# Layer-norm normalising on POOL, and expert weights split with other engines and fewer operations

## The edit

Layer norm: VectorE's two normalisings (`normed`, `xh`) are gone. POOL computes minus the mean beside the variance plus epsilon, raises it to -0.5, and then normalises itself, (x - mean) * rstd, in one tensor_scalar. In POOL's program `rstd_2` now stands behind `xh_low`.

Weights: ScalarE writes the high parts of W1 and W2 straight from the unscaled stage with the scale folded in, and scales only W1's first 128 rows in place, for POOL, which now does only that low part. The low parts of W1's mixed rows and of W2 move to VectorE with the scale folded in (`split` twice in its program). The copy of W1's 64 tail rows into the BIAS block moves from ScalarE to a DMA in SBUF, issued before the next W1 load.

```diff
@@ -164,6 +164,7 @@
         minus_row = sb("minus_row", [128, 1], F32)
         stat = sb("stat", [128, 2, 2, 6], F32)
         mv = sb("mv", [128, 2, 2, 2], F32)
+        minus_mean = sb("minus_mean", [128, 2, 2], F32)
         rstd = sb("rstd", [128, 2, 2], F32)
         minus_half = sb("minus_half", [128, 1], F32)
         mx = sb("mx", [128, 2, NH], F32)
@@ -227,9 +228,9 @@
         away_ready = sem("away_ready")
         bias_ready = sem("bias_ready")
         w1_scaled = sem("w1_scaled")
-        w2_scaled = sem("w2_scaled")
+        tail_copied = sem("tail_copied")
+        w1_mix_lo = sem("w1_mix_lo")
         w1_hi = sem("w1_hi")
-        w1_low0 = sem("w1_low0")
         w1_zeroed = sem("w1_zeroed")
         b1_parked = sem("b1_parked")
         b1_stored = sem("b1_stored")
@@ -286,9 +287,9 @@
                        ("keep_queries", 1), ("keep_xhT", 7), ("exponentials", 3), ("xh_high", 6), ("split", 0),
                        ("keep_normedT", 0), ("weightsT_0", 3))
         DVE_PROGRAM = (("statistics_1", 0), ("keep_values_1", 1), ("weightsT_1", 4),
-                       ("residual", 5), ("xh", 6), ("normed", 0), ("head_blocks", 1), ("add_bias", 2),
-                       ("normalise", 4), ("keep_logits", 7), ("row_max", 2))
-        POOL_PROGRAM = (("rstd_1", 0), ("softmax_shift", 3), ("split", 0), ("rstd_2", 5), ("xh_low", 6),
+                       ("residual", 5), ("split", 0), ("head_blocks", 1), ("add_bias", 2),
+                       ("normalise", 4), ("keep_logits", 7), ("row_max", 2), ("split", 0))
+        POOL_PROGRAM = (("rstd_1", 0), ("softmax_shift", 3), ("split", 0), ("xh_low", 6), ("rstd_2", 5),
                         ("split", 0))
         STEPS = NT + 1 + max(lag for program in (PE_PROGRAM, ACT_PROGRAM, DVE_PROGRAM, POOL_PROGRAM)
                              for _, lag in program)
@@ -375,6 +376,8 @@
                 if e >= 1:
                     sp.wait_ge(w1_hi, 2 * e)
                     sp.wait_ge(w1_lo, 2 * e)
+                    sp.wait_ge(w1_mix_lo, 2 * e)
+                    sp.dma_start(w1s[0:LC, e - 1, BIAS, :], w1s[0:LC, e - 1, MIX, :]).then_inc(tail_copied, 16)
                 packed(w1stage, W1[e], w1_loaded)
                 if e >= 1:
                     sp.wait_ge(w2_hi, 2 * e)
@@ -395,6 +398,7 @@
             sp.wait_ge(xs_zeroed, 16)
             sp.wait_ge(b1_stored, 16 * 2)
             sp.wait_ge(w1_loaded, 16 * 3 * NE)
+            sp.wait_ge(tail_copied, 16 * (NE - 1))
             sp.wait_ge(w2_loaded, 16 * NE)
 
         @block.gpsimd
@@ -444,22 +448,33 @@
                 pool.tensor_tensor(s, s, mx[:, t % 2, :].unsqueeze(2).to_broadcast([128, NH, L]),
                                    ALU.subtract).then_inc(s_sub, 1)
 
+            def normed(out, t, ln):
+                return pool.tensor_scalar(out[:, :], x2[:, t, :], minus_mean[:, ln, t % 2:t % 2 + 1],
+                                          rstd[:, ln, t % 2:t % 2 + 1], ALU.add, ALU.mult)
+
             def inverse_deviation(t, ln, eps, ready, shifted, done):
                 r = rstd[:, ln, t % 2:t % 2 + 1]
                 pool.wait_ge(ready, t + 1)
                 pool.tensor_scalar(r, mv[:, ln, t % 2, 1:2], eps, None, ALU.add).then_inc(shifted, 1)
-                pool.wait_ge(shifted, t + 1)
+                pool.tensor_scalar(minus_mean[:, ln, t % 2:t % 2 + 1], mv[:, ln, t % 2, 0:1], -1.0, None, ALU.mult
+                                   ).then_inc(shifted, 1)
+                pool.wait_ge(shifted, 2 * t + 2)
                 pool.tensor_tensor(r, r, minus_half[:, :], ALU.pow).then_inc(done, 1)
 
             def rstd_1(t):
-                if t >= 2:
-                    pool.wait_ge(xn_ready, t - 1)
                 inverse_deviation(t, 0, 1e-6, mv1, rstd1a, rstd1)
+                pool.wait_ge(rstd1, t + 1)
+                if t >= 1:
+                    pool.wait_ge(xnT_mm, t)
+                normed(xn, t, 0).then_inc(xn_ready, 1)
 
             def rstd_2(t):
-                if t >= 2:
-                    pool.wait_ge(xh_ready, t - 1)
                 inverse_deviation(t, 1, 1e-5, mv2, rstd2a, rstd2)
+                pool.wait_ge(rstd2, t + 1)
+                if t >= 1:
+                    pool.wait_ge(xh_hi, t)
+                    pool.wait_ge(xh_lo, t)
+                normed(xhf, t, 1).then_inc(xh_ready, 1)
 
             def xh_low(t):
                 pool.wait_ge(xh_hi, t + 1)
@@ -468,20 +483,10 @@
 
             def split_low(e, k):
                 if k < 2:
-                    pool.wait_ge(w1_hi, 2 * e + k + 1)
+                    pool.wait_ge(w1_scaled, 2 * e + k + 1)
                     c = slice(k * FF // 2, (k + 1) * FF // 2)
                     pool.tensor_tensor(w1s[:, e, LO, c], w1stage[:, HI, c], w1s[:, e, HI, c], ALU.subtract
-                                       ).then_inc(w1_low0, 1)
-
-                    pool.wait_ge(w1_low0, 2 * e + k + 1)
-                    mix = w1s[LC:128, e, MIX, c]
-                    pool.tensor_tensor(mix, w1stage[LC:128, MIX, c], mix, ALU.subtract).then_inc(w1_lo, 1)
-                    pool.wait_ge(w1_lo, 2 * e + k + 1)
-                else:
-                    r = slice((k - 2) * NF // 2, (k - 1) * NF // 2)
-                    pool.wait_ge(w2_hi, 2 * e + k - 1)
-                    pool.tensor_tensor(w2s[:, e, 1, r, :], w2stage[:, r, :], w2s[:, e, 0, r, :], ALU.subtract
-                                       ).then_inc(w2_lo, 1)
+                                       ).then_inc(w1_lo, 1)
 
             for step in range(STEPS):
                 if step == 4:
@@ -597,10 +602,9 @@
                     if k == 0:
                         act.wait_ge(w1_loaded, 16 * 3 * (e + 1))
                     c = slice(k * FF // 2, (k + 1) * FF // 2)
-                    act.activation(w1stage[:, :, c], w1stage[:, :, c], ACT.Copy, scale=SF).then_inc(w1_scaled, 1)
-                    act.wait_ge(w1_scaled, 2 * e + k + 1)
-                    act.activation(w1s[0:LC, e, BIAS, c], w1stage[0:LC, MIX, c], ACT.Copy)
-                    act.activation(w1s[:, e, HI:MIX + 1, c], w1stage[:, :, c], ACT.Copy).then_inc(w1_hi, 1)
+                    act.activation(w1s[:, e, HI:MIX + 1, c], w1stage[:, :, c], ACT.Copy, scale=SF).then_inc(w1_hi, 1)
+                    act.wait_ge(w1_hi, 2 * e + k + 1)
+                    act.activation(w1stage[:, HI, c], w1stage[:, HI, c], ACT.Copy, scale=SF).then_inc(w1_scaled, 1)
                 else:
                     if k == 2:
                         act.wait_ge(w2_loaded, 16 * (e + 1))
@@ -608,9 +612,7 @@
                             act.wait_ge(bias_mm, 1)
                             act.wait_ge(wt_mm, 4)
                     r = slice((k - 2) * NF // 2, (k - 1) * NF // 2)
-                    act.activation(w2stage[:, r, :], w2stage[:, r, :], ACT.Copy, scale=SF).then_inc(w2_scaled, 1)
-                    act.wait_ge(w2_scaled, 2 * e + k - 1)
-                    act.activation(w2s[:, e, 0, r, :], w2stage[:, r, :], ACT.Copy).then_inc(w2_hi, 1)
+                    act.activation(w2s[:, e, 0, r, :], w2stage[:, r, :], ACT.Copy, scale=SF).then_inc(w2_hi, 1)
 
             away_from_row()
             for step in range(STEPS):
@@ -669,16 +671,10 @@
                         dve.tensor_scalar(hot[:, k, i * HL:(i + 1) * HL, :].rearrange("p l m -> p (l m)"),
                                           away[0:TH, i, :], float(k * TH), None, ALU.is_equal).then_inc(hot_ready, 1)
 
-            def normed(t):
-                dve.wait_ge(rstd1, t + 1)
-                if t >= 1:
-                    dve.wait_ge(xnT_mm, t)
-                dve.scalar_tensor_tensor(out=xn[:, :], in0=x2[:, t, :], scalar=mv[:, 0, t % 2, 0:1],
-                                         in1=rstd[:, 0, t % 2:t % 2 + 1].to_broadcast([128, C]),
-                                         op0=ALU.subtract, op1=ALU.mult).then_inc(xn_ready, 1)
-
             def statistics_1(t):
                 dve.wait_ge(x_kept, t + 1)
+                if t >= 2:
+                    dve.wait_ge(xn_ready, t - 1)
                 dve.bn_stats(stat[:, 0, t % 2, :], x2[:, t, :]).then_inc(stat1, 1)
                 dve.wait_ge(stat1, t + 1)
                 dve.bn_aggr(mv[:, 0, t % 2, :], stat[:, 0, t % 2, :]).then_inc(mv1, 1)
@@ -746,18 +742,25 @@
                 dve.scalar_tensor_tensor(out=x2[:, t, :], in0=p_x[:, 0:C], scalar=1.0, in1=x2[:, t, :],
                                          op0=ALU.mult, op1=ALU.add).then_inc(x2_ready, 1)
                 dve.wait_ge(x2_ready, t + 1)
+                if t >= 2:
+                    dve.wait_ge(xh_ready, t - 1)
                 dve.bn_stats(stat[:, 1, t % 2, :], x2[:, t, :]).then_inc(stat2, 1)
                 dve.wait_ge(stat2, t + 1)
                 dve.bn_aggr(mv[:, 1, t % 2, :], stat[:, 1, t % 2, :]).then_inc(mv2, 1)
 
-            def xh(t):
-                dve.wait_ge(rstd2, t + 1)
-                if t >= 1:
-                    dve.wait_ge(xh_hi, t)
-                    dve.wait_ge(xh_lo, t)
```

(20 more changed lines are left out.)

## The computation

```python
def _ln_c(v, eps=1e-06):
    m = jnp.mean(v, axis=1, keepdims=True)
    s = jnp.var(v, axis=1, keepdims=True)
    return (v - m) / jnp.sqrt(s + eps)
...
    x = x + _L0_conv_ref(_ln_c(x), Wq, Wk, Wv, Wo_w, Wo_b, rel_pos_bias, rel_coords)
    t = _to_tokens(x)
    t = t + _L0_ffn_ref(_ln_t(t), Ws, bs, W1, b1, W2, b2)
...
        routes = jnp.argmax(route_prob, axis=-1)
        h = jax.nn.gelu(jnp.einsum('td,edf->tef', xt, W1) + b1, approximate=False)
        out = jnp.einsum('tef,efd->ted', h, W2) + b2
```

## Where the time went without the edit

| | |
|---|---|
| median of 3 runs | 373.05 us (367.65 to 374.59) |
| profiled execution, its own time | 366.85 us |
| its span | 365.1 us |
| TensorE matmul busy | 294.2 us (81%) |
| VectorE (DVE) busy | 234.9 us (64%) |
| ScalarE (ACT) busy | 213.5 us (58%) |
| POOL busy | 150.2 us (41%) |
| 60 to 160 us: TensorE, VectorE, ScalarE, POOL busy | 86.3, 83.1, 74.8, 73.6 us |
| granted TensorE clock, share of full speed, 40 to 80 / 80 to 120 / 120 to 150 / 150 to 180 us | 0.79 / 0.91 / 0.89 / 0.77 |
| granted TensorE clock from 200 us to the end | 0.91 |

### One profiled run, no edit

One profiled execution on the slowest core, in us unless ns is written; L12 is line 12 of the kernel. 1 busy time (PEld: TensorE's weight loads), 2 busy tenths in 40 slices (PEclk: granted clock), 3 DMA queues, 4 the chain that ended last, 5 costly groups with the idle time before them and its releaser, 6 DMA issues. The chain is left out here.

```text
span 365.1 us, 9431 instructions
## 1 busy us (share of the span) xinstructions
PE 294.2 (81%) x3541; PEld 257.8 (71%) x3541; DVE 234.9 (64%) x489; ACT 213.5 (58%) x461; POOL 150.2 (41%) x208
## 2 busy tenths in 40 slices
PE   0397488788888888888757638999999999996964
PEld 0365267666767677676547518999999999995953
DVE  1344856998898879866438104588888888741542
ACT  2529456777787768777345505567666676642532
POOL 4004566787777867848216772000000000025540
PEclk9999666999898879877657857999999999997888
DMA  7943095523332322324100231002122221112233
GB/s 269 228 118 65 13 302 203 170 65 111 87 88 89 88 88 66 92 63 116 39 2 21 104 108 59 13 5 74 58 77 65 66 78 53 34 34 66 65 108 99
DMA packets 25983, 32.38 MB, mean 89 GB/s; under 512 B 4279, under 2 KB 21818, under 8 KB 25683
## 3 DMA queue, kind: packets, MB, share of 16 engines
q1 hardware_dynamic: 23363, 23.00, 23.2%
q0 software_dynamic: 2288, 6.69, 5.2%
q10 hardware_dynamic: 288, 2.10, 1.5%
HBM read 21.72 MB, written 9.17 MB: 85 GB/s over the span
## 5 line engine op out<-in xcount | busy, mean ns | idle before, releaser
L1269 DVE TENSOR_TENSOR hp<-hf,hp 128x384 f16<-128x384 f32 x78 | 43.5, 561 | 47.7 <-ACT hf L1128 32.6
L1125 ACT ACTIVATE hp<-p_h 128x384 f16<-128x384 f32 x78 | 38.3, 492 | 50.4 <-PE p_h L1336 26.0
L1091 POOL DMA_INDIRECT w1stage<-sorted_outputs,row x16 | 15.5, 968 | 115.3 <-DMA sorted_outputs<-yo 104.9
L1361 PE MATMUL p_y<-w2s,hp 128*128 128x192 f16 x288 | 34.2, 270 | 13.0 <-issue 10.8
L1336 PE MATMUL p_h<-tokT,w1d 128*128 128x128 f16 (+1 forms) x690 | 42.9, 219 | 0.0
L1336 PEld LDWEIGHTS p_h<-tokT,w1d 128*128 128x128 f16 (+1 forms) x690 | 40.1, 97 | 0.0
L1361 PEld LDWEIGHTS p_y<-w2s,hp 128*128 128x128 f16 x288 | 27.0, 106 | 18.5 <-issue 15.5
L1336 PE MATMUL p_h<-xhT,w1s 128*128 128x128 f16 (+1 forms) x480 | 36.2, 239 | 3.7 <-issue 2.9
L1128 ACT ACTIVATE hf<-p_h 128x384 f32<-128x384 f32 x78 | 38.1, 488 | 0.0
L1361 PE MATMUL p_y<-w2d,hp 128*128 128x192 f16 x414 | 37.9, 246 | 0.0
L1336 PEld LDWEIGHTS p_h<-xhT,w1s 128*128 128x128 f16 (+1 forms) x480 | 33.2, 108 | 5.0 <-issue 4.0
(11 more groups left out here) (181 smaller groups left out, 634.7 us busy)
## 6 DMA issues: line engine op xcount, KB each, us to landing
w2stage<-in_L_ffn_W_dram SPq DMA_DIRECT2D x9, 576.0 KB, 5.1
w1stage<-in_L_ffn_W_dram SPq DMA_DIRECT2D x9, 384.0 KB, 3.5
w1stage<-in_L_ffn_W_dram SPq DMA_DIRECT2D x18, 192.0 KB, 4.0
sorted_tokens<-xhT POOLq DMA_DIRECT2D x1, 2944.0 KB, 15.5
tok<-sorted_tokens SPq DMA_DIRECT2D x23, 128.0 KB, 2.2
sorted_outputs<-yo SPq DMA_DIRECT2D x23, 96.0 KB, 1.6
xin<-in_x_dram SPq DMA_DIRECT2D x8, 192.0 KB, 5.0
out_dram<-outc SPq DMA_DIRECT2D x8, 192.0 KB
```

Of the source, the lines that this page charges most:

```text
L1091: pool.indirect_dma_start(out=sel[:, t % GB, :], out_offset=None, in_=ys, in_offset=bass.IndirectOffsetOnAxis(ap=row[:, t:t + 1], axis=0)) ...
L1125: act.activation(hp[:, n % 2, 0, HF * h:HF * h + HF, :], p_h[n % 2][h][:, 0:HF * T].rearrange("p (f t) -> p f t", f=HF), ACT.Gelu, scale=1 ...
L1269: dve.tensor_tensor(hp[:, n % 2, 1, HF * h:HF * h + HF, :], hf[:, n % 2, h, :].rearrange("p (f t) -> p f t", f=HF), hp[:, n % 2, 0, HF * h ...
L1361: mm = pe.matmul(y, hp[:, n % 2, a, f, :], w[:, b, f, :], start=False, stop=(f == NF - 1 and m == 2))
```

## Measured

Change in run time: +1.9%.

The changed kernel took 376.85 us (median of 10 runs, 372.87 to 382.99) against 369.36 us (366.35 to 374.59) for the kernel before: a ratio of 1.0186, 95% interval 1.0128 to 1.0245. Slower by about 7 us, where 7 us faster was forecast: 366 us, from the 373.05 us of the first three runs of the kernel before. Timed again on another chip, the ratio was 1.0345 (1.0272 to 1.0419): 379.56 against 368.02 us. Ratios use fast runs only and medians all runs, so the two can differ a little. The profiled execution took 375.11 us, its span 373.3 us.

The account below looks back on a forecast made before the run. VectorE was taken to close the attention stage's loop; 0.25 to 0.7 us saved in each of about 15 steps gave 4 to 10 us, taken as 7 us. Predicted 366 us, 8 in 10 between 357 and 375 us.

Parts of the forecast that it names:

- VectorE closes the loop: Attention stage, 9.1 us steps: no engine is full, but TensorE waits 1.2 us a step for VectorE's normalised attention output.
- about 15 steps: Attention stage, roughly 40 to 185 us: each step saves 0.25 to 0.7 us, together 4 to 10 us.
- VectorE's load falls by 0.25 us a step: VectorE, attention stage: 1.6 us of normalisings removed, 1.35 us of w1 and w2 splits added per step.
- The way to the other side: New VectorE splits contend with POOL, 0.5 us a step more, 381 us; slower by over 2% given 0.12.
- The better place in the step: VectorE's stretch before the attention output shortens by about 1.0 us; the stretch after it grows by 0.5 to 0.8 us.
- POOL and ScalarE as slack: Attention stage: POOL does net 0.8 us less a step, ScalarE some 1.5 us less; neither closes the loop, so only slack.

## Review

### Why the prediction was wrong

**The main cause.** VectorE, meant to be relieved, got more to do in every step of the attention stage: the two normalisings that left it had cost 1591 ns, the two weight splits that came to it cost 2102 ns. Its steps at TensorE's full granted clock went from 8.21 to 8.83 us on average. The dearest piece is the low part of W1's mixed rows: it has both inputs in SBUF and waits for whatever POOL is running, 1309 ns on average where it needs 558. With its second input taken from PSUM instead it took 557 to 558 ns every time, and the kernel fell from 379.56 to 373.46 us. That waiting, 0.75 us a step, is not new: the normalisings had as much of it, and the change neither removed nor added it. By this run 0.75 us a step is worth 6.1 us, so the 0.51 us that VectorE gained is worth some 4 us, an estimate. The second cause is a late start: the load of expert 1's W1 slipped behind the 2.9 MB zeroing write, VectorE stood still for it for 7.6 us, and the first attention output came 5.8 us later. Issuing the zeroing one step later brought that output 3.7 us forward. With that and the input in PSUM together the kernel took 368.80 us, against 368.02 us for the kernel before.

**VectorE closes the loop: right at the full clock, not in every step.** TensorE waited 13.6 us for the attention output before and 14.1 us after, over 11 and 10 steps. The sum of VectorE's mean durations in a step went from 7.97 to 8.47 us, and steps of 7.8 to 8.5 us at the full clock became 8.7 to 8.9. When 0.75 us of its work fell away, the shortest became 7.4 to 7.7 us and the time fell. But the prediction counted its effect for each of about 15 steps, and 5 of 12 before, 7 of 12 after, ran below the full clock: there TensorE was busy for 9.8 of 10.6 us, and at a mean clock of 0.68 or 0.82 a step took no longer after the change (10.6 against 10.7 to 10.8 us, 9.0 to 9.3 against 9.3 to 9.5).

**VectorE's load falls by 0.25 us a step: wrong, and this is the step that turned the sign.** The sum took the removed normalisings at 900 and 691 ns, as measured in the attention stage, and the incoming w1 split at 0.55 us, from an operation of the expert stage. The first two durations hold waits for POOL (the shortest instances took 405 and 418 ns, the medians 1064 and 607); the last was measured mostly where POOL ran nothing (561 ns for 128x384, the median 558). Like against like, without waits: 0.84 us goes, 0.56 + 0.75 = 1.31 us comes, so VectorE's own work grows by almost 0.5 us. And the waits for POOL did not leave with the normalisings, taking 420 ns for one without a wait: (900 - 420) + (691 - 420) = 0.75 us a step before, 1309 - 558 = 0.75 us after. They moved into the new operation, which stands at the same place of the step, beside POOL's softmax shift. Measured: 1591 ns out, 2102 ns in.

The normalisings themselves show it. Timelines of POOL and VectorE, kernel before:

```profile
101.88 1.47 POOL L444 TENSOR_TENSOR sc<-sc,mx 128x768 f32<-128x768 f32 x1
102.79 0.78 DVE L758 SCALAR_TENSOR_TENSOR xhf<-x,mv,rstd 128x192 f32<-128x192 f32 x1
103.31 1.03 POOL L473 TENSOR_TENSOR w1s<-w1stage,w1s 128x384 f16<-128x384 f32 x1
103.49 1.07 DVE L676 SCALAR_TENSOR_TENSOR xn<-x,mv,rstd 128x192 f32<-128x192 f32 x1
```

POOL's operations end at 103.35 and 104.34, VectorE's at 103.57 and 104.56, 0.22 us later both times. The residual, of the same size and with one input in PSUM, takes 357 ns in every step. The Trainium skill, page "SBUF — State Buffer", section "Who interferes with whom", says that a VectorE instruction with two SBUF inputs contends with a GpSimd instruction (POOL) that reads SBUF, and that the order of issue decides which of the two waits. The traces agree on the first, by 558 ns with the input in PSUM against up to 1831 ns, and on the second where VectorE's split, begun 0.06 us behind POOL's 1.47 us operation, was the one that waited.

**The way to the other side: right in kind, underrated, and its total is in part luck.** The prediction gave as its strongest rival contention with POOL, 0.5 us a step more on VectorE, 8 us over the kernel before. VectorE's excess was 0.51 us a step and the kernel 7.5 us over, but some of that came from the late start, which the rival did not have. Nearly all of the waiting fell on the w1 split (0.75 us); the w2 split, at the end of the step where POOL runs short operations of at most 0.6 us or waits, took 793 ns, against 750 undisturbed. The durations that spoke for it, 900 and 691 ns for the normalisings against 357 ns for the residual of the same size, were already in the prediction.

**The better place in the step: did not pay.** The stretch of VectorE's step from the residual to the attention output was to shorten by 1.0 us. It lost 1.59 us and got 1.31, so 0.28; the stretch behind it grew by 0.79.

**The start was not looked at: missed.** The prediction counted steps only. In the trace W1's next load follows POOL's low part, which ends 1.7 us later than POOL's last one before, and the new tail copy, 0.6 us more; 1.8 us of delay were there before it, on VectorE. The write comes no later, as the diff takes POOL's w2 part from between its w1 part and the write. So the write was issued 0.7 us ahead of the load instead of 1.5 us behind it, the load landed at 56.9 instead of 50.4 us, and the first attention output started 5.8 us later. One step's delay of the write brought that output 3.7 us forward. The Trainium skill, page "DMA: Bandwidth & Descriptors", section "Queues, rings and completion order", says that each DMA engine takes turns between the queues that have work for it. That fits a load which gets through a large write of another queue, but slowly: from issue to landing 7.7 us instead of 4.3 for the two 192 KB parts, and 4.8 with the write issued one step later.

**POOL and ScalarE as slack: right, and without effect.** POOL's normalising took 503 ns, as estimated, and POOL waits 23 us of 100 for VectorE's statistics. ScalarE lost 21 us over the whole kernel and turned them into waits. But the pairing matters: with only the normalising moved and the weights split as before, VectorE shed 20 us of 100, POOL's busy share rose from 74% to 83%, and the kernel took 376.62 us against 368.49. So a lighter VectorE alone is no gain either; what sets the longer steps of that kernel stays open.

**What stays open.** The excess itself differs between the chips, 1.9% and 3.4%. With the PSUM input and the later zeroing together 0.8% was left, which no run took apart. The granted clock from 60 to 160 us was 0.90 before and 0.84 after, and two more of the twelve steps ran below the full clock. The five steps at the full clock are 0.6 us longer each, which is 3 of the 8.5 us that twelve steps lost; the rest goes with the steps below it, and whether the change brings them about was not isolated. In the kernel with only the zeroing later, the clock there was 0.80 and the attention stage still ended 6.2 us earlier than in the changed one, so the lower mean does not by itself tell the time.

### What to carry to other kernels

Price an operation at the place where it will stand: a duration read beside a busy POOL holds the wait for it, and when the operation goes, the wait can stay with whatever two-input operation comes next. In a VectorE-bound step beside POOL, prefer operations with one input in PSUM or only one in SBUF, and check both sides of a move (in and out) with durations of the same kind. Count a saving only for the steps that its engine sets: here those at the full clock. After an edit to what a load waits for, look at what else is issued around it, above all a large write whose own time does not matter.

### What the runs showed of the hardware

Whether VectorE waits for POOL's running operation depends on where an input lies. Same shape, output and place: 555 to 1831 ns with both inputs in SBUF, 557 to 558 ns over 14 instances with one in PSUM, although POOL ran the same 1.47 us operation alongside. It goes both ways: POOL's 0.91 us operation took 1.24 us beside a waiting split, and 0.91 again in all 16 instances once the split read PSUM. And a wait taken away is not won in full: 0.75 us less on VectorE in a step, for 14 splits, gave 6.1 us, as the W1 load became the next wait (11.4 us instead of 5.0). A step with TensorE's clock granted in full took 8.83 us on average in the changed kernel and grew or shrank with VectorE's work; one at a mean clock of 0.68 took 10.6 to 10.8 us, changed or not.
